# A graph network in one kernel: the rotation products in one instruction, a wait of VectorE moved, and the seventh tile's rows of the last pass sent row by row by ScalarE

### What is the reference?

```python
edge_index = jnp.stack([src, dst])
h = jnp.maximum(_layernorm(x), 0.0);  x = x + L0(h)   # two SAGE convolutions: mean of x[src] over dst, twice
h = jnp.maximum(_layernorm(x), 0.0);  x = x + L1(h)   # sheaf: per edge
#   Fve, Fue = householder(mlp(...))                    4x4 rotations of the edge's two ends
#   msg = jnp.einsum('eka,ekb,ebh->eah', Fve, Fue, xjr)
#   agg = segment_sum(msg * (dis[col] * dis[row])[:, None, None], col)
h = jnp.maximum(_layernorm(x), 0.0);  x = x + L2(h)   # linear on (x[dst], x[src] - x[dst]), mean over dst
h = jnp.maximum(_layernorm(x), 0.0);  x = x + L3(h)   # GIN
#   msg = relu(x[src] + edge_attr @ W_edge.T + b_edge);  agg = segment_sum(msg, dst)
```

### What was edited?

Three parts. (1) In SHEAF the four products of the two rotations become one instruction, and `sides_taken` is signalled by the scaling before it. (2) VectorE's wait for `acc_cleared` stands ahead of the first addition to `acc` and no longer ahead of the branch. (3) GIN's seventh tile in the last group of each octet is no longer gathered by GpSimd: ScalarE sends its 128 rows in 14 pieces of 9 or 10, behind each copy and each relu of the octet's first seven groups. The pieces in SAGE0 are also cut at other places.

```diff
-ABOVE = (SAGE0, LINEAR)
+ABOVE = (SAGE0, LINEAR, GIN)
...
-                        _, rows_ = nc.values_load_multi_w_load_instructions(aboveI[:, p:p + 32], engines=[act.engine])
+                        _, rows_ = nc.values_load_multi_w_load_instructions(aboveI[:, p:p + min(32, last - p)], engines=[act.engine])
                         for r, row in enumerate(rows_):
                             act.dma_start(above[p + r:p + r + 1, 0:width], table[bass.ds(row, 1), 0:width])\
                                 .then_inc(above_in[k][half_], 16)
...
-                    some(0, 32)
+                    some(0, 16)
                     relu_rows(1, j, B)
-                    some(32, 96)
+                    some(16, 64)
+                    some(64, 96)
...
+                pieces = [part * P // (2 * (OCT - 1)) for part in range(2 * OCT - 1)]
+
+                def some(e, part):
+                    if part < 2 * (OCT - 1):
+                        fetch(GIN, e.before(e.s), pieces[part], pieces[part + 1])
 
                 def relu(e, j):
                     act.wait_ge(attrT_ready, e.nth(3))
                     copy(hreT[:, 0:P], attrP).then_inc(attrT_copied, 1)
+                    some(e, 2 * e.s)
 
                     act.wait_ge(summed[e.h], e.summed(GIN))
                     act.wait_ge(pre_relu, e.nth(1))
                     nc.scalar.activation(msg[e.h][:, :, :], relu_in, ACT.Relu).then_inc(msg_ready[e.h], 1)
+                    some(e, 2 * e.s + 1)
...
-            dve.wait_ge(acc_cleared, 1)
...
-                    ch.add(tt(ue, sides[:, :, 1, :, :], along(scales[:, :, 1, :], 3, D), ALU.mult))
-                    ms = ch.value()
+                    tt(ue, sides[:, :, 1, :, :], along(scales[:, :, 1, :], 3, D), ALU.mult).then_inc(sides_taken, 1)
...
-                    dve.wait_ge(dve_chain, ms)
-                    tt(prod_[:, :, 0, :, :], along(ve[:, :, 0, :], 2, D), ue, ALU.mult).then_inc(sides_taken, 1)
-                    for a in range(1, D):
-                        last = tt(prod_[:, :, a, :, :], along(ve[:, :, a, :], 2, D), ue, ALU.mult)
-                    ch.add(last)
+                    dve.wait_ge(sides_taken, n + 2)
+                    ch.add(tt(prod_.rearrange("p t a b k -> p (t a) b k"), along(ve.rearrange("p t a k -> p (t a) k"), 2, D),
+                              along(ue.rearrange("p t b k -> p t (b k)"), 2, D), ALU.mult))
...
+                    if k == SAGE0 and e.first() and e.c == 0:
+                        dve.wait_ge(acc_cleared, 1)
                     dve.wait_ge(added[e.h], e.summed(k))
...
-                    n = UT - (e.s == OCT - 1)
+                    n = UT - 2 * (e.s == OCT - 1)
                     if n < UT:
-                        for half_ in range(2):
-                            dve.wait_ge(side_in[GIN][half_], e.octet(16 * P // 2, 16 * P // 2))
-                        tt(relu_in[:, n, :], side[:, 0:C], of_edges[:, n, :], ALU.add)
+                        for fetched, rows_, t in ((side_in, side, UT - 1), (above_in, above, UT - 2)):
+                            for half_ in range(2):
+                                dve.wait_ge(fetched[GIN][half_], e.octet(16 * P // 2, 16 * P // 2))
+                            tt(relu_in[:, t, :], rows_[:, 0:C], of_edges[:, t, :], ALU.add)
```

More of the change, by code:

```diff
@@ L1142, in fetch @@
                 def fetch(k, e, first, last):
-                    table, width = {SAGE0: (tab_h0, C), SAGE1: (tab_h1, HID), LINEAR: (tab_h3, C)}[k]
+                    table, width = {SAGE0: (tab_h0, C), SAGE1: (tab_h1, HID), LINEAR: (tab_h3, C), GIN: (tab_h4, C)}[k]
                     for p in range(first, last, 32):
@@ L1154, in fetch @@
                                 .then_inc(above_in[k][half_], 16)
-                        if at_ + 32 == P // 2:
+                        if at_ + min(32, last - p) == P // 2:
                             above_indices(half_, bass.ds(e.octet(1, 1), 1))
@@ L1254, in sorted_ @@
                 fetching(LINEAR, rows4)
-                for k in range(2):
-                    act.wait_ge(above_index[k], 16 * NOCT * len(ABOVE))
+                pieces = [part * P // (2 * (OCT - 1)) for part in range(2 * OCT - 1)]
+                def some(e, part):
+                    if part < 2 * (OCT - 1):
+                        fetch(GIN, e.before(e.s), pieces[part], pieces[part + 1])
                 def relu(e, j):
@@ L1269, in relu @@
                             projected(j)
+                act.wait_ge(stored, stores(B, GIN, NCH))
                 octets(act, relu, None)
+                for k in range(2):
+                    act.wait_ge(above_index[k], 16 * NOCT * len(ABOVE))
                 for j in range(CI, NCH):
@@ L1932, in sheaf @@
                         gather_term(out_.rearrange("p t f -> p (t f)")).then_inc(done, 1)
-            VEC_CHAIN, MES_CHAIN, NORM_CHAIN = 10, 9, 6
+            VEC_CHAIN, MES_CHAIN, NORM_CHAIN = 10, 8, 6
             start = ch.n
```

### What did one profiled run look like?

The page is one execution under the profiler, slowest core; times in us unless marked ns, Lnnn a source line. Parts: engine busy times, 40 slices in busy tenths (PEclk is TensorE's granted clock), DMA queues, the critical chain, the costliest instruction groups (busy, mean ns, idle before and its releaser), DMA issues.

```text
span 10864.0 us, 188727 instructions
## 1 busy us (share of the span) xinstructions
PE 6064.5 (56%) x33212; PEld 5077.6 (47%) x33212; DVE 4547.1 (42%) x11040; ACT 2100.0 (19%) x5704; POOL 7726.0 (71%) x8177
## 2 busy tenths in 40 slices
PE   3555555535555555777777775444444445555555
PEld 2444444434444544666666664333333333333334
DVE  4444444413333333888888885122222222222222
ACT  1000000000000001666666663000000001111111
POOL 4777777677777775766666665777777767777775
PEclk7666666666666665887887877556565666555566
DMA  4111111112222221111111111111111111111111
GB/s 54 32 32 31 33 31 32 28 52 59 60 59 60 59 60 44 43 42 41 41 41 41 41 41 31 30 30 31 30 31 30 31 30 35 34 34 34 35 34 38
DMA packets 616091, 427.28 MB, mean 39 GB/s; under 512 B 441017, under 2 KB 484093, under 8 KB 615085
## 3 DMA queue, kind: packets, MB, share of 16 engines
q0 software_dynamic: 261312, 349.04, 13.2%
q1 hardware_dynamic: 327501, 64.66, 3.1%
q10 hardware_dynamic: 26272, 5.00, 0.3%
HBM read 386.47 MB, written 31.56 MB: 38 GB/s over the span
## 4 chain that ended last, share of the span: by engine, by line
POOL 41%; issue 23%; PE 16%; DVE 14%; ACT 3%; DVEq 2%; DMA 0%; POOLq 0%; SPq 0%; ACTq 0%
POOL ringS L885 21%; PE psA L1283 11%; POOL srcI L885 10%; POOL dstI L885 10%; DVE work L1651 3%; DVE onehot L1651 2%; PE psD L1283 2%; DVEq L2242 2%; PE psB L1283 2%; ACT onehot L1213 2%; DVE prod L1651 1%; DVE psB L1651 1%; PE psC L1283 1%; DVE vecs L1651 1%; DVE vecA L1651 1%
## 5 line engine op out<-in xcount | busy, mean ns | idle before, releaser
L885 POOL DMA_INDIRECT ringS<-tab_h,ixS x3328 | 3144.4, 945 | 1279.2 <-issue 1022.9
L1283 PE MATMUL psA<-onehot,msg 128*64 128x128 f32 x6656 | 1426.7, 404 | 1070.1 <-DVE onehot L1651 744.9
L1651 DVE TENSOR_TENSOR acc<-acc,psA 64x128 f32 (+2 forms) x1040 | 293.8, 283 | 4118.8 <-PE psA L1283 3995.4
L1283 PE MATMUL psA<-onehot,ringS 128*65 128x128 f32 (+2 forms) x4992 | 1111.4, 415 | 1592.3 <-DVE onehot L1651 867.9
L885 POOL DMA_INDIRECT srcI<-tab_h,ixS x1664 | 1572.0, 945 | 507.7 <-issue 502.8
L1283 PEld LDWEIGHTS psA<-onehot,msg 128*64 128x64 f32 x6656 | 1288.6, 216 | 1328.8 <-issue 1327.0
L1283 PEld LDWEIGHTS psA<-onehot,ringS 128*65 128x65 f32 (+2 forms) x4992 | 1021.5, 257 | 1659.5 <-issue 1659.5
L885 POOL DMA_INDIRECT dstI<-tab_h,ixS x1510 | 1426.4, 945 | 460.7 <-issue 458.5
L1651 DVE TENSOR_TENSOR onehot<-psD,rel 128x1024 f32<-128x1024 f32 x832 | 1014.9, 1220 | 247.7 <-issue 247.7
L885 POOL DMA_INDIRECT ringS<-tab_sheaf,ixS x832 | 791.1, 951 | 456.4 <-issue 242.9
L1283 PE MATMUL psA<-onehot,srcI 128*65 128x128 f32 (+2 forms) x2496 | 559.5, 417 | 779.6 <-DVE onehot L1651 536.3
(11 more groups left out here) (256 smaller groups left out, 8299.1 us busy)
## 6 DMA issues: line engine op xcount, KB each, us to landing
side<-tab_h SPq DMA_DIRECT2D x9856, 0.2 KB
above<-tab_h ACTq DMA_DIRECT2D x6528, 0.2 KB
ringS<-tab_h,ixS POOLq DMA_INDIRECT x3328
side<-tab_h SPq DMA_DIRECT2D x3328, 0.5 KB
srcI<-tab_h,ixS POOLq DMA_INDIRECT x1664
dstI<-tab_h,ixS POOLq DMA_INDIRECT x1510
ringS<-tab_sheaf,ixS POOLq DMA_INDIRECT x832
attr<-in_edge_attr SPq DMA_DIRECT2D x207, 64.0 KB
```

The costliest lines, as they stand in the source:

```text
L885: pool.indirect_dma_start(slot, None, table[:, :], bass.IndirectOffsetOnAxis(ap=index, axis=0))\
L1283: return nc.tensor.matmul(out_, lhsT, rhs, start=start, stop=stop)
L1651: return v.tensor_tensor(out_, a, b, op)
```

### How fast was the old version?

| stretch (us) | what it is | GpSimd's gathers | VectorE busy | ScalarE busy |
|---|---|---|---|---|
| 0 to 10864 | profiled execution, 10865.79 us; span 10864.0 | 8177 | 42% | 19% |
| 4300 to 5000 | in SHEAF | 504 | 581.47 us | 455.74 us |
| 5000 to 5600 | in SHEAF | 422 | 512.63 us | 403.62 us |
| 7000 to 8000 | in LINEAR | 800 | 217.97 us | 25.26 us |
| 9600 to 10400 | in GIN | 642 | 179.61 us | 84.97 us |

### What was expected?

GpSimd's gathers were taken to bound four of five edge passes, with VectorE 86% busy in the sheaf pass. Gains of 17 (start), 25 (sheaf) and 20 us (last pass) sum to 62, giving 10808 us, range 10772 to 10856.

### Faster or slower?

New time over old: 1.0263, so slower.

The changed kernel takes 11159.31 us (median; 11155.88 to 11168.08) against 10871.49 us for the kernel before: ratio 1.0263, 95% interval 1.0249 to 1.0276. Both medians are of four runs. It is 288 us slower. The prediction was 10808 us.

A forecast was written before the change was run, and what follows sets the result against it.

The forecast's parts named there:

- The start: Kernel start: with VectorE's wait for clearing acc moved, GpSimd's 18.6 us idle shrinks; about 17 us gained, all on the path.
- The sheaf pass: Sheaf pass: four products become one, saving 0.19 us in each of 208 groups, 40 us; 25 us counted after parameter waits.
- 46 waits: Sheaf pass: VectorE waits for parameters in 3 groups of 8, 46 waits among 124; there the saving only lengthens waits.
- the price of a piece: Last pass, ScalarE: a piece of 9 rows takes 4.7 us, at 0.39 us a row plus about 1.1 us register loads.
- the forecast of 79: Last pass, ScalarE's octet: seven groups of about 9.75 us, 8 us for the last, 2.7 us projection, near 79 us.
- The comparison built on it: Last pass: ScalarE's octet near 79 us just loses to GpSimd's gathers at 77.4 us, by 1.5 us an octet.
- The way to the other side: Last pass: pieces of 5.2 us make ScalarE's octet 86 us, the pass grows 160 us, kernel near 10990; slower overall: 0.07.
- The slack of three groups: Last pass: three groups of slack, 30 us, hide most of ScalarE's loss of 1.5 us an octet.
- The gain of 32 us from 26 gathers less: Last pass: 26 gathers fewer take 32 us off GpSimd; 20 us counted as gained.

### Why was the prediction wrong?

Measured: the change made the kernel 288 us slower (11159 us; forecast 10808 us, a gain of 62). The main cause is ScalarE's queue in the last pass. It takes 91.5 us for its work and waiting in an octet (8 groups of 1024 edges) where the gathers need 77.4 us, and 25.8 us of that are 14 register loads, ten of them slow because they begin at a column that is no multiple of four. With the first two parts of the change alone (one product instruction in the sheaf pass and the moved wait, with the new cuts of the first pass) the kernel took 10835.25 us, 41 us less than before, so the rows sent by ScalarE cost 288 + 41 = 329 us. With only the loads' first column moved down to a multiple of four (and so up to three registers more in a load) the kernel took 10908.81 us, 33 us more than before: 255 of the 329 us came back. The other 74 us are the rest of the queue's work, 128 sends of about 0.37 us and the faster loads: an octet of 81.9 us is still longer than the 78.7 us of the kernel that gathers the tile.

- The start: forecast 17 us, because VectorE no longer waits for the clearing of `acc` before its branch. Right: an idle time of 18.6 us of GpSimd went, and the second pass began 17.7 us earlier (12.0 us in the trace of the kernel with the first two parts alone).
- The sheaf pass: forecast 25 us, 40 us of VectorE's time less what a wait for the parameters takes back. Right: one product of 685 ns stands for four of 281 ns, and from the pass's first gather to the next pass's first it took 24.8 us less (22.4 in the kernel with the first two parts alone). The wait grew by 8.9 us in 1400, about 15 us in the pass, and 40 less 15 is the 25. One of its readings has another source than it names: the row cited for 46 waits gives 46.6 us, and the 46 waits stand in the trace's list of waits. VectorE is busy 83 and 85% in the two stretches of the table, where the prediction says 86%. Together the two brought 41 us when they stood alone (interval 24 to 54 us; 42 forecast).
- The step that failed is the price of a piece: "with register loads (about 1.1 us a piece, an estimate) a piece of 9 rows takes 4.7 us". The rows were right, 3.45 us. The loads took 1.84 us on average, 2.13 to 2.35 in ten of fourteen, so a piece of 9 rows took 5.9 to 6.2 us from one activation to the next where its load was slow and nothing else stood between. The prediction names no row for its 1.1 us. With a first column that is a multiple of four 9 registers take 0.97 us, so the figure fits four of the fourteen pieces and no others. This was a mis-sized term: 14 times 0.74 us are 10.4 of the 12.5 us an octet by which the forecast of 79 fell short. The bookkeeping around it was near: the last group took 8.9 us and not 8, and two pieces of 4.7 us were entered as 9.75 us, with 0.35 us that no row is named for.
- The comparison built on it was too close: 79 us of ScalarE against 77.4 us of GpSimd. Where two queues balance, each 0.7 us on a piece is 10 us an octet and 260 us in the pass. The way to the other side that the prediction named, pieces of 5.2 us and 10990 us, was this mechanism, and it got too small a chance; even its octet of 86 us was short of 91.5.
- The slack of three groups, 30 us, was expected to hide most of a loss of 1.5 us an octet, 39 us in 26 octets. That sum was fair for its input. It hides a lag once, and the lag came to 14 us in each octet (octets took 89 to 92 us), some 370 us in the pass.
- The gain of 32 us from 26 gathers less seems to have been too high as well. With the loads and nearly all sends of the last pass taken off ScalarE the kernel took 10820.49 us (one run), 15 us less than with the tile gathered. VectorE then waits 7.0 us an octet for the tile that SyncE sends, which would explain it; this was not tested.
- It was not that the relu stands behind a piece (a load and its sends): with both pieces behind the relu the kernel took 11713.06 us (one run), since ScalarE then idles 3.0 us before each relu.

The loads bear on a sentence of the Trainium skill, in "Runtime: NRT & Kernel Launch", section "Instruction fetch mechanics": a TENSOR_LOAD costs about 200 ns a register even in bulk. The page speaks of registers loaded from HBM; here the row numbers lie in SBUF. This case's trace agrees with the figure for loads with a first column that is no multiple of four (2.35 us with 10 registers, 2.14 with 9, so 0.21 us for one more) and not for the others, where 32 registers take 2.14 us, 0.07 us each.

### What carries over to other kernels?

Work moved to an idle engine goes into its queue, and busy time doesn't show queue work: ScalarE was at 19% busy, and 72 of 800 us in the last pass, and its queue was the limit there. Add up loads and sends by their own rows, at the sizes and first columns that the new code has, for the whole loop, and call it no gain if the sum comes near the limit that it relieves. Read registers from columns that are multiples of four, in multiples of four, and put such queue work where the engine waits anyway.

### What did the runs show of the hardware?

- A register load of ScalarE costs by groups of four, if its first column (4 bytes each) is a multiple of four: 9 registers 0.97 us, 10 registers 1.18, 11 registers 1.38, 12 registers 0.97 (the kernel with the loads moved down), 32 registers 2.14 (the kernel before). A full group costs about (2.14 - 0.97) / 5 = 0.23 us and a register left over 0.21 us. With another first column each register costs 0.21 us: 9 registers 2.14 us, 10 registers 2.35. The kernel with the loads moved down changed the first column and the number of registers together; the durations by number tell them apart, since 12 registers are faster than 9 were. The changed kernel shows it too, in its first pass: 16 registers from column 48 take 1.20 us, less than 9 registers from column 9 in the last pass, though the loads of 16 from column 0 there take 1.3 to 2.2 us. Whether the numbers of the registers play a part was not tried.
- A row send, with the two register instructions ahead of it, takes about 0.37 us of the queue. They overlap with ScalarE's activations: in the changed kernel the load behind the copy at 9233.31 us starts 14 ns after the copy's start, and the copy takes 0.28 us.
